# A decoder block on one core: 19 instead of 28 constant products on TensorE ahead of the first transposed block

### What is the reference?

```python
def _L0_attn_ref(x, gamma):
    sq = jnp.sum(x * x, axis=-1)
    xy = jnp.einsum('bie,bje->bij', x, x)
    dist_sq = sq[:, :, None] + sq[:, None, :] - 2.0 * xy
    dist_sq = jnp.maximum(dist_sq, 0.0)
    attn = jax.nn.softmax(-gamma * dist_sq, axis=-1)
    return jnp.einsum('bij,bje->bie', attn, x)
...
x = x + _L0_attn_ref(_layernorm(x, axis=-1), L0_attn_gamma)
x = x + _L0_xattn_ref(_layernorm(x, axis=-1), ctx_1024, ctx_1024, ...)
x = x + _L0_ffn_ref(_layernorm(x, axis=-1), ...)
```

### Which lines change?

The first entry of WARM falls from 28 to 19. The other entries, the order of the steps and the use of the banks stay.

```diff
 WARM = {
-    "y1T:0.0": 28, "sqT:0.0": 4, "probs:0.0": 2, "y1T:3.0": 3, "maxima:0.0": 2, "probs:3.0": 4,
+    "y1T:0.0": 19, "sqT:0.0": 4, "probs:0.0": 2, "y1T:3.0": 3, "maxima:0.0": 2, "probs:3.0": 4,
     "scores:0.0": 1,
 }
```

### What does the profiler show before the change?

How to read it: one execution, slowest core, us unless ns; L and a number is a source line. 1 busy time by engine, 2 the same in 40 slices (tenths; PEclk the granted TensorE clock), 3 DMA queues, 4 the chain that set the end, 5 groups by cost and what they waited for, 6 DMA issues and landing times.

```text
span 182.3 us, 4382 instructions
## 1 busy us (share of the span) xinstructions
PE 173.4 (95%) x1514; PEld 123.6 (68%) x1514; DVE 150.5 (83%) x433; ACT 105.8 (58%) x219; POOL 60.7 (33%) x123
## 2 busy tenths in 40 slices
PE   6999999999899998999999999999997999999894
PEld 2355785477766685545465467775677969899893
DVE  7827879989999999998998998987299389699552
ACT  3036995979857396969789678979834040110100
POOL 4789733302363143855410002004397400010000
DMA  4930071636266554543742000001400010010002
GB/s 99 335 153 0 4 213 50 176 103 192 79 162 162 156 161 129 159 125 92 198 130 62 14 7 12 8 5 50 192 4 0 4 58 2 16 45 0 32 0 86
DMA packets 20003, 15.84 MB, mean 87 GB/s; under 512 B 1621, under 2 KB 18133, under 8 KB 19833
## 3 DMA queue, kind: packets, MB, share of 16 engines
q1 hardware_dynamic: 19982, 15.57, 29.1%
HBM read 9.19 MB, written 6.37 MB: 85 GB/s over the span
## 4 chain that ended last, share of the span: by engine, by line
PE 72%; DVE 19%; issue 3%; ACT 3%; POOL 1%; ACTq 0%; DVEq 0%
PE bank L1440 15%; DVE nm L1091 9%; PE bank L1371 8%; PE bank L1344 7%; PE bank L1316 6%; PE bank L1214 6%; PE bank L1263 6%; PE bank L1210 5%; PE bank L1279 4%; DVE y L989 3%; PE bank L1421 3%; PE bank L1340 2%; PE bank L1367 2%; ACT w L857 2%; PE bank L1390 2%
## 5 line engine op out<-in xcount | busy, mean ns | idle before, releaser
L1091 DVE TENSOR_REDUCE nm<-bank 128x3 f32<-128x462 f32 (+1 forms) x88 | 48.6, 614 | 0.8 <-PE bank L1316 0.6
L919 ACT ACTIVATE pt<-bank 128x512 f32<-128x512 f32 x80 | 43.3, 604 | 3.8 <-PE bank L1344 2.7
L1440 PE MATMUL bank<-ewT,ym 128*128 128x128 f32 x256 | 32.5, 277 | 0.0
L1440 PEld LDWEIGHTS bank<-ewT,ym 128*128 128x128 f32 x256 | 30.3, 192 | 0.2
L1316 PE MATMUL bank<-ks,qs 99*128 99x308 bf16 (+1 forms) x170 | 25.2, 262 | 0.0
L1344 PE MATMUL bank<-qs,ks 105*128 105x256 bf16 (+1 forms) x96 | 21.6, 309 | 0.0
L1316 PEld LDWEIGHTS bank<-ks,qs 99*128 99x128 bf16 x170 | 15.1, 98 | 8.3 <-DVE nm L1091 2.2
L1186 DVE TENSOR_TENSOR ym<-bank,y3T 128x512 f32<-128x512 f32 x24 | 15.1, 684 | 4.9 <-PE bank L1421 4.9
L798 POOL TENSOR_SCALAR ve<-mv 128x2 f32<-128x2 f32 (+1 forms) x6 | 1.3, 210 | 50.2 <-DVE mv L984 50.0
L1371 PE MATMUL bank<-pt,vm 128*32 128x256 f32 (+1 forms) x192 | 17.3, 456 | 0.0
L1263 PE MATMUL bank<-y1Tg,y1T 128*128 128x512 f32 x32 | 16.6, 601 | 0.3 <-ACT y1Tg L837 0.3
(11 more groups left out here) (143 smaller groups left out, 287.8 us busy)
## 6 DMA issues: line engine op xcount, KB each, us to landing
ks<-k_scratch SPq DMA_DIRECT2D x4, 480.0 KB, 4.5
q_scratch<-qpart SPq DMA_DIRECT2D x8, 192.0 KB, 2.1
qs<-q_scratch SPq DMA_DIRECT2D x8, 192.0 KB, 3.4
xs<-in_x_dram SPq DMA_DIRECT2D x4, 256.0 KB, 4.2
q_scratch<-qpart SPq DMA_DIRECT2D x8, 128.0 KB, 2.4
qs<-q_scratch SPq DMA_DIRECT2D x8, 128.0 KB, 3.1
mask_all<-e_scratch SPq DMA_DIRECT2D x1, 1024.0 KB, 4.5
k_scratch<-mask_all SPq DMA_DIRECT2D x4, 240.0 KB, 2.6
```

The costliest lines, as they stand in the source:

```text
L919: nc.scalar.activation(pt[:, n % RING, :], at("scores", b, i)[:, :], ACT.Exp).then_inc(exps, 1)
L1091: v.tensor_reduce(nm[b][:, n:n + heads], at("maxima", b, g)[:, 0:heads * J].rearrange("p (s j) -> p s j", s=heads), AX.X, ALU.max, negate= ...
L1440: last = mm(at("experts", b, p)[:, tile(t)], ym[:, e, tile(t)], ewT[:, e, :], start=False, stop=(e == E - 1), skip_group_check=True)
```

### How fast was the old version?

| | us |
|---|---|
| median of the timed runs | 183.21 |
| the profiled execution, its span | 182.3 |
| TensorE (PE) busy | 173.4 (95%) |
| VectorE (DVE) busy | 150.5 (83%) |
| ScalarE (ACT) busy | 105.8 (58%) |
| GpSimd (POOL) busy | 60.7 (33%) |
| all 44 constant products (line 1210), busy | 13.6 |

### Faster or slower?

The edit saved 0.66% of the run time.

| | before (28 products) | after (19 products) |
|---|---|---|
| median time of 20 runs, us | 182.87 (181.85 to 184.51) | 181.56 (180.70 to 182.78) |
| ratio of times, with 95% interval | | 0.9934 (0.9912 to 0.9955) |
| profiled execution, span, us | 182.3 | 179.6 |
| TensorE busy in it, us | 173.4 (95%) | 170.5 (95%) |

The ratio says 182.87 x 0.0066 = 1.2 us gained, between 0.8 and 1.6 us. The two profiled spans differ by 2.7 us, more than twice that. In the timed runs with a recorded span the time is 1.7 us above it (181.28 us for the 179.6 us here). Later runs of the kernel before show the same distance (182.75 us with a span of 181.0 us), so its profiled execution took about 182.3 + 1.7 = 184.0 us, over a microsecond above its median. So the pair of traces shows the mechanism, and the timed runs show the size.

The account below looks back on a forecast made before the run. TensorE's own constant products were taken to bound the kernel's head; nine fewer at 0.21 us save 1.9 us, all reaching the end: 183.21 - 1.9 = 181.3 us. Predicted 181.4 us, range 180.8 to 183.5 us.

Parts of the forecast that it names:

- the constant products ahead of the first transposes: Head of TensorE: rows written at 7.94 us, yet transposes begin at 10.48 us, straight behind 28 constant products.
- cheap ones: Last nine constant products on TensorE: each 0.21 us at the higher rate, so removing them saves 1.9 us.
- 14 would still run at the low rate and five at the high one: Head of TensorE: some 14 products at 0.43 us intervals, five cheap ones after the step; transposes at about 8.6 us.
- the other kind of outcome: First element's distances: TensorE falls back to 0.43 us intervals, adding 3.4 us, about 184.7 us; slower by over 0.5%: 0.15.
- the whole 1.9 us: Behind the head: all work hangs on earlier TensorE, VectorE and ScalarE work, so 1.9 us reaches the end.
- the sum: Whole kernel: 183.21 us less 1.9 us for nine products gives 181.3 us.
- 0.6 us to spare: First element's squares on GpSimd: ready at 9.10 us, wanted by TensorE at about 9.7 us.
- GpSimd's squares of the other elements: Later on GpSimd: ready unmoved at 21.95 us, TensorE would ask at about 22.6 us, 0.6 us later.

### Why was the prediction right, and which term was too large?

- That the constant products ahead of the first transposes stood on the path, and that those saved would be cheap ones: right, and it is the main cause of the gain. Nine products at 0.21 us are 1.9 us; with nine more than before (37) the transposes began 1.83 us later and the kernel took 185.04 us, 2.5 us more than the 182.56 us beside it.
- That with 19 products 14 would still run at the low rate and five at the high one, the transposes then starting at 8.6 us: not so in the profiled run. The rate rose at 5.27 us and not at 7.46 us, the products ended at 7.58 us, and the transposes started at 7.83 us, behind the first rows.
- That the other kind of outcome, a fall of TensorE's rate, was less likely: right. The distances of the first element ran at the same 0.86 us a pair as before. With as few as 14 products, all at the low rate, the rate had risen by the next constant products (four in 1.03 us).
- That the whole 1.9 us would reach the end, for a time of about 181.3 us: this term was too large. Measured were 1.2 us (0.8 to 1.6 us) and 181.56 us, inside the range. That the time came so close is in part luck: the sum starts from 183.21 us, a median of three runs, and over 20 runs the kernel before took 182.87 us, from which the same sum gives 181.0 us. Two things took from the gain.
- First, the inputs were not all there. The forecast took the end of the squares, 9.10 us, and of the rows, 7.94 us, from one trace as if they stood still, and gave the squares 0.6 us to spare. They hang on the landing of gamma: GpSimd took it up between 3.90 and 4.87 us in six traces, a spread of 1.0 us, and the squares ended 5.0 to 5.1 us later in each. In the profiled run with 19 products the squares ended at 9.88 us and TensorE waited 0.33 us for them. With 14 products the median was the same 181.56 us. Of the nine products part had been hiding these waits.
- Second, work behind moved into work that had not. GpSimd's memsets of vm and vt did not come earlier (14.51 us, 13.99 us before), VectorE's `nrb` came 2.2 us earlier and fell among them: 1.02 us in place of 0.23 us. From the first distances to the first turned probabilities the kernel lost 0.5 us (7.54 us against 7.05 us; 7.55 us with 14 products). With the memsets given to ScalarE this was 7.04 us again, and the kernel with 19 products took 181.03 us; with 28 products the same edit gave a ratio of 1.0006, nothing. The traces show the 0.5 us in this stretch; that it reaches the end of the kernel is not clear of the runs' spread.
- 1.9 - 0.5 us for the memsets leaves 1.4 us, which is within the interval. The rest of the way to 1.2 us may be the waits for rows and squares, in the runs in which they come last; how often they do was not measured.
- That GpSimd's squares of the other elements would not be in the way: right, ready at 22.02 us and taken at 22.81 us.

The Trainium skill, page "SBUF — State Buffer", section "Who interferes with whom", says that VectorE's tensor_scalar can enter a mode that uses the ports it shares with GpSimd, that whichever engine issues first holds them for a whole instruction, and that the other blocks. The traces agree: the tensor_scalar `nrb` went from 0.23 to 1.02 us beside the memsets and ended at 16.80 us, with the second of them (16.78 us), while the scalar_tensor_tensor one line ahead of it (`rma`, two inputs from SBUF beside a GpSimd memset that reads nothing) stayed at 0.22 us.

### What carries over to other kernels?

A price read from one trace is a price at that execution's phase: before counting a shift whole, ask for each input at the new time what it hangs on, and by how much that moves from run to run. Products that only keep TensorE busy are free up to the moment at which the next real input lands, and cost their full interval beyond: 14 and 19 gave the same median here, 28 cost 1.2 us more, 37 another 2.5 us. When work moves earlier against an engine that doesn't move, look at what now lies beside it, on VectorE and GpSimd above all.

### What did the runs show of the hardware?

- TensorE's rate rose at a different time in each execution, though the first product began at 1.50 or 1.51 us in all six: weight loads went from 0.43 us apart to 0.21 us at 4.89, 5.27, 6.57, 7.35 and 7.46 us, and with 14 products not before the last of them. 512 columns in 0.43 us are the lower of its two levels (1.2 GHz), in 0.21 us the higher (2.4 GHz). The profile's granted clock stands at 1.00 over the first 10 us of the kernel before, so here the level had to be read from the spacing of the loads. The Trainium skill, page "TensorE: Matmul & The Clock Gate", Part 1, tells of half the clock when idle, the whole after sustained work, and a moment of rise that varies from run to run; the traces agree that it varies. The same part puts the variation at 500 ns either way; the six traces show more, 2.6 us between the earliest and the latest.
- A VectorE instruction of four columns (0.23 us) can cost 1.02 us beside GpSimd's memsets. A pair of 128x128 instructions took 1.45 us or 2.25 to 2.46 us beside the same eight GpSimd products, one or the other whatever the number of constant products; their phase is the likely reason, not tested.
